# Row maxima as fp16 values of one DVE instruction, in a planned four-layer attention and MoE kernel

## Chip, cores and metric
The kernel runs on one core of a Trainium2 chip. The metric is device time of one launch in microseconds (us), the median of several runs. The engines are named as in the profile: PE (TensorE, matrix products), DVE (VectorE), ACT (ScalarE), POOL (GpSimd) and SP (SyncE, which issues the DMAs).

## What is computed
Input is x, 16 batches of 128 tokens of width 128, and a context of 77 tokens for each batch. Four layers follow one another, each behind a layer norm:

```python
x = x + softmax(ln(x) @ ctx^T) @ ctx                       # A: one head
x = x + attention(ln(x) @ mixed weights, 16 heads) @ Wo    # B: top-2 of 4 experts mix Wq, Wk, Wv per batch; bias bo
x = x + cross_attention(ln(x), ctx, 16 heads, rope) @ Wo   # C
y = h + ln(causal_attention(h, 16 heads)); h = ln(x)       # D
x = x + y + ln(top-2 of 8 experts' MLP(y), 128 -> 512 -> 128)
```

For this case only the softmax of B, C and D matters. For each head and each query row the kernel takes the row's maximum off the scores before the exponential. Any number may be taken off a row, since numerator and denominator of the softmax are scaled alike: it only has to lie near the maximum.

## The kernel before, in words
Two batches make a job, so there are 8 jobs. Five lanes (0 to 4) carry a job each through A, B, C and D; lanes 0 to 2 carry a second one. "Lane" 5 is the MoE of all jobs, one after another (16 pieces of two hidden blocks each), and lane 6 the preparation of the weights (`split`, `part`: fp32 weights into high and low fp16 halves by ACT and DVE). A job is a fixed list of steps (`way`, L82). The string `ORDER` (L113) names the lane whose next step comes next, 836 steps in all, and `TAKEN` (L126) the PSUM bank (of 8) that each use takes, so both fix one common order for all engines: each engine walks through the same list `STEPS`, does its own part of every step, and waits on semaphores. An engine never passes over a step that waits.

The steps around the change, for each job and each of the layers B, C, D (24 times in all):
- `stack`: PE spreads Q and K, three banks are copied out by ACT (L846) and one by DVE (L1081).
- `M` 0 and 1 (one for each batch of the job): PE computes the scores with queries in rows (L656) into four banks (four heads each); DVE reduces each bank to four negated maxima (L1088, four instructions per step, 192 in all) into the fp32 tile `negmax`, and counts `s_mred`. The reduce is also what frees the bank.
- behind `M` 1, DVE waits for its own reduces (L1091), copies `negmax` into slot 0 of the fp16 tile `m8` (L1092, linked: it waits for its end), and writes the remainder `negmax - m8[...,0]` into slot 1 (L1093), which counts `s_m8`. `m8` has 8 slots per head, the other six are zero.
- `mt`: PE waits for `s_m8` (L583) and transposes `m8` (L586); ACT copies the result into `mT` (L810).
- `E` 0 and 1: PE computes the scores again with keys in rows; ahead of the product Q times K it adds the maxima by a product of `mT` with a 0/1 matrix, `two` (L649), whose rows pick slots 0 and 1. ACT takes the exponential (L863).
- `PV`: PE applies the probabilities (L670).

The helper `link` (L896) makes DVE wait for the end of one instruction. Other names that occur: `B.mix` (L530) is the product that mixes the expert weights of layer B, `A.o` the last product of layer A (L551) with DVE's scaled addition (L975), `MoE` lines are L743 to L745 and L681 to L694 on PE, L889 on ACT, L1108 on DVE and L1202 on POOL.

Of the kernel before, what the change touches and what calls it, by code (L numbers as in the profile page):

```python
# [10 lines left out]
ALU = mybir.AluOpType  # L11
# [70 lines left out]
def way(lane):  # L82
# [28 lines left out]


ORDER = (  # L113
    "0101033240310241030120210421040201424164063101066602010204264616401201043321104021302021430602012032"
    "1104261010230410212014340162213140201324010124310144010210304342021340132061231023042130101313411032"
    "1340213012431004321310200413240320410343210232011022535125355114535525410553512450150135205125550154"
    "5305024515532535051052550135501203512404155052241500035542153052554253105523550352143152541050253341"
    "0520152153042551054514215505521055355245103555415432505152524505502135253102305542550521233503155421"
    "2350155215215532055215345452515024525003515551250515454250501205055245054250251450155510520025554025"
    "5105254515522145505250525515205150552551251510522500155521215025015015525255015255521555555015102552"  # L120
    "5555511555251521555255551552155555512515551251552515255555255525555552552555555255255525555555255525"
    "555555555555555555555555555555555555"
)


TAKEN = (  # L126
    "0123456701234657012346571023645710236547102536247513062475134067253407125347012653467503412670543126"
    "7051423670514627054126370514263571406235714056231406523154702631457024635704263157024637102543671025"
    "3741625137425160374265013765041367504163275064130275413027541630725416037251462053174260351432605143"
    "7206513472106347021643567024153670461753046157230461735041273504123650413650416752416572346572347615"  # L130
    "2476152047561340576415736241572431056743107564307562043750621437502143750421650734165047316054173265"
    "4127634127643154273652706432573065417301675041256370142563720164357126435172437521367521607526170562"
    "3105623410562314576213456724135704213570542713615427615402615401276354012603514267315462715246751240"
    "6753240165324601572430157420315764031567036105326107536410753624106725431625043762504372504367251367"
    "2153604125364017236401523614057361540726135460721354072134702516370251763425076342517603251476032175"
    "6032175460213745620173462051374260513746201534760213"
)


# [48 lines left out]
def build(nc, x, ctx, turned, pack, rows, half, w1, w2, b2, out):  # L188
    with ExitStack() as stack:
# [6 lines left out]
        def per_lane(make, name, *a):  # L196
            return [make(f"{name}{s}", *a) for s in range(LANES)]
# [58 lines left out]
        hl = per_lane(sb, "hl", [128, 4, W], F16)  # L256
        qk = per_lane(sb, "qk", [128, 2, NT, W], F16)
        val = per_lane(sb, "val", [128, SPS * NH // 2, PAIR])
        negmax = per_lane(sb, "negmax", [128, SPS, NH])
        m8 = per_lane(sb, "m8", [128, SPS, NH, 8], F16)  # L260
        mT = [t[:, 0, :] for t in hl]

# [53 lines left out]
        s_mixed = per_lane(sem, "s_mixed")  # L316
        s_hi = per_lane(sem, "s_hi")
        s_hl = per_lane(sem, "s_hl")
        s_m8 = per_lane(sem, "s_m8")
        s_bias = per_lane(sem, "s_bias")  # L320
        s_qkf = per_lane(sem, "s_qkf")
        s_hlC = per_lane(sem, "s_hlC")
# [32 lines left out]
        def layer(g, L):  # L355
            return turn(LAYERS, g, L)
# [152 lines left out]
        def _(pe):  # L509
# [8 lines left out]
            def hop_step(g, st):  # L518
# [26 lines left out]
                elif h == "A.pT":  # L545
                    for i in range(SPS):
                        last = pe.transpose(o[0:NKC, i * T:(i + 1) * T], pA[s][:, i, :], ident)
                elif h == "A.o":
                    pe.wait_ge(s_ctx[s], 32 * (g + 1))
                    for i in range(SPS):  # L550
                        last = mm(o[:, i * D:(i + 1) * D], pAT[s][:, i * T:(i + 1) * T], cin[s][:, i, :],  # L551
                                  start=True, stop=True)
                elif h == "C.k":
                    mm(o[:, 0:SPS * NKC], P("wk"), ctxT[s][:], start=True, stop=True)
                    last = mm(o[:, 256:256 + SPS * NKC], P("wkp"), ctxT[s][:], start=True, stop=True)
                elif h == "C.v":
                    for i in range(SPS):
                        last = mm(o[0:NKC, i * D:(i + 1) * D], ctxT[s][:, i * NKC:(i + 1) * NKC], P("wv"),
                                  start=True, stop=True)
                elif h == "B.hid":  # L560
                    last = mm(o[:, 0:SPS], P("wg1"), pooled[s][:], start=True, stop=True)
                elif h == "B.lg":
                    for i in range(SPS):
                        last = mm(o[:, i * E0:(i + 1) * E0], hidw[s][:, i, :], P("wg2"), start=True, stop=True)
                elif h == "B.qk":
                    for n in range(2):
                        for i in range(SPS):
                            last = mm(o[:, n * W + i * T:n * W + (i + 1) * T], wc[s][:, i, n * D:(n + 1) * D],
                                      xnT[s][:, i * T:(i + 1) * T], start=True, stop=True)
                elif h == "B.v":  # L570
                    for i in range(SPS):
                        last = mm(o[:, i * D:(i + 1) * D], xnT[s][:, i * T:(i + 1) * T],
                                  wc[s][:, i, 2 * D:3 * D], start=True, stop=True)
                elif h in ("C.q", "D.qk"):
                    a, b = ("wq", "wqp") if h == "C.q" else ("dq", "dk")
                    mm(o[:, 0:W], P(a), xnT[s][:], start=True, stop=True)
                    last = mm(o[:, W:2 * W], P(b), xnT[s][:], start=True, stop=True)
                elif h == "D.v":
                    for i in range(SPS):
                        last = mm(o[:, i * D:(i + 1) * D], xnT[s][:, i * T:(i + 1) * T], P("dv"),  # L580
                                  start=True, stop=True)
                elif h.endswith("mt"):
                    pe.wait_ge(s_m8[s], layer(g, h[0]))  # L583
                    half_bank = o[:].bitcast(F16)
                    for i in range(SPS):
                        last = pe.transpose(half_bank[:, i * T:(i + 1) * T],  # L586
                                            m8[s][:, i, :, :].rearrange("p h e -> p (h e)"), ident16)
                elif h.endswith("pt"):
                    for n in range(2 * SPS):
                        last = pe.transpose(o[:, n * T:(n + 1) * T], po[s][:, n * T:(n + 1) * T], ident)  # L590
                elif h.endswith("oT"):
                    for i in range(SPS):
                        last = pe.transpose(o[:, i * T:(i + 1) * T], on[s][:, i, :], ident)
                elif h.endswith("wo"):
                    for i in range(SPS):
                        last = mm(o[:, i * D:(i + 1) * D], oT[s][:, i * T:(i + 1) * T],  # L596
                                  P("wo0" if h[0] == "B" else "wo1"), start=True, stop=True)
                elif h == "D.yT":
                    pe.wait_ge(s_y[s], g + 1)
                    for i in range(SPS):  # L600
                        last = pe.transpose(o[:, i * T:(i + 1) * T], y[s][:, i, :], ident)
                elif h == "D.lg":
                    for i in range(SPS):
                        last = mm(o[:, i * E1:(i + 1) * E1], yT[s][:, i * T:(i + 1) * T], P("gate"),
                                  start=True, stop=True)
                elif h == "D.cT":
                    pe.wait_ge(s_comb[s], g + 1)
                    last = pe.transpose(o[0:SPS * E1, 0:T], comb[s][:].rearrange("p i e -> p (i e)"), ident)
# [284 lines left out]
        def _(dve):  # L893
# [141 lines left out]
            for g, st in STEPS:  # L1035
# [47 lines left out]
                elif kind == "M":  # L1083
# [1 line left out]
                    nk, n = KEYS[L], NUMBER[g, st]  # L1085
                    dve.wait_ge(s_mfull, n + 1)
                    for q in range(NQ):
                        dve.tensor_reduce(negmax[s][:, i, NT * q:NT * (q + 1)], bank(g, st, q)[:, 0:NT * nk].rearrange(  # L1088
                            "p (t k) -> p t k", t=NT), X_AXIS, ALU.max, negate=True).then_inc(s_mred, 1)
                    if i == SPS - 1:  # L1090
                        dve.wait_ge(s_mred, NQ * (n + 1))  # L1091
                        link(dve.tensor_copy(m8[s][:, :, :, 0], negmax[s][:]))  # L1092
                        dve.tensor_tensor(m8[s][:, :, :, 1], negmax[s][:], m8[s][:, :, :, 0], ALU.subtract  # L1093
                                          ).then_inc(s_m8[s], 1)
                elif kind == "split":
                    piece = part_of_w1(st[2])
                    dve.wait_ge(s_w1hi, st[2] + 1)
# [210 lines left out]
```

## Time and profile before

| | |
|---|---|
| median of 3 runs | 484.89 us (484.7 to 485.55) |
| the profiled execution, whole time | 483.96 us |
| its span, first to last instruction | 481.8 us |
| mean granted TensorE clock | 0.980 |
| PE busy | 441.4 us (92%), 7733 products |
| DVE busy | 353.5 us (73%), 1089 instructions |
| ACT busy | 367.0 us (76%) |
| POOL busy | 236.4 us (49%) |

An engine's busy time is an average over stages, so the tables by stretch of time say more: the opening up to 34 us (loads, layers A), attention alone up to 150 us, attention and MoE side by side up to 420 us, and the last two MoE jobs. The chain of waits is the list of pieces that ended last, followed back from the end: what is on it was waited for.

### The profile page before, as it was taken

How to read it: one execution, taken by the hardware profiler on the slowest of the kernel's cores; microseconds unless marked ns; L12 is line 12 of the kernel's file. 1: busy time of each engine (PE TensorE's matmuls, PEld its weight loads, DVE VectorE, ACT ScalarE, POOL GpSimd, SP SyncE). 2: the span in 40 equal slices, each digit the busy share in tenths (PEclk: the TensorE clock that was granted, in tenths of full speed). 3: DMA queues.
4: the chain of work that ended last, by engine and by line, in shares of the span. 5: the costliest groups of instructions: out<-in, count | busy, mean ns of one | idle time of the engine just before them, and what ended most of it. 6: DMA issues, size and time to landing. Idle time of an engine off the chain costs nothing.

```text
span 481.8 us, 18999 instructions
## 1 busy us (share of the span) xinstructions
PE 441.4 (92%) x7733; PEld 365.5 (76%) x7733; DVE 353.5 (73%) x1089; ACT 367.0 (76%) x910; POOL 236.4 (49%) x512
## 2 busy tenths in 40 slices
PE   7769888888889999999999999999999999999793
PEld 5536566666667888787888788898798888789693
DVE  3589999888897767697976885769836939456663
ACT  5777788797898887987779778887796586576452
POOL 6763241123226673658454455556535665766402
PEclk8978999999999999999999999999999999999997
DMA  6930000000000000000000000000000000000000
GB/s 193 380 142 1 9 3 10 9 3 3 3 3 14 3 14 2 14 3 7 9 14 3 4 1 3 14 3 1 3 15 2 1 14 2 3 12 1 12 2 12
DMA packets 7949, 11.46 MB, mean 24 GB/s; under 512 B 600, under 2 KB 7224, under 8 KB 7480
## 3 DMA queue, kind: packets, MB, share of 16 engines
q1 hardware_dynamic: 7864, 10.24, 6.5%
q8 instruction: 63, 1.03, 0.9%
q14 instruction: 22, 0.18, 0.1%
HBM read 9.19 MB, written 1.05 MB: 21 GB/s over the span
## 4 chain that ended last, share of the span: by engine, by line
PE 60%; DVE 21%; POOL 9%; issue 4%; ACT 4%; SPq 1%; DMA 0%; POOLq 0%; DVEq 0%; ACTq 0%
PE bk L681 9%; DVE negmax L1088 8%; PE bk L670 6%; PE bk L743 5%; PE bk L690 5%; PE bk L745 4%; PE bk L744 4%; PE bk L656 3%; PE bk L694 3%; PE bk L649 2%; ACT w1f L863 2%; PE bk L626 2%; PE bk L642 2%; PE bk L590 1%; PE bk L596 1%
## 5 line engine op out<-in xcount | busy, mean ns | idle before, releaser
L889 ACT ACTIVATE hT<-bk,pk 128x256 f32<-128x256 f32 x256 | 107.4, 484 | 29.8 <-PE bk L745 29.3
L863 ACT ACTIVATE w1f<-bk 128x512 f32<-128x512 f32 (+1 forms) x192 | 98.8, 601 | 22.4 <-PE bk L656 21.6
L1202 POOL TENSOR_TENSOR w2f<-hT,w2f 128x256 f16<-128x256 f32 x112 | 75.4, 680 | 77.7 <-DVE w2f L1108 77.6
L1088 DVE TENSOR_REDUCE negmax<-bk 128x4 f32<-128x512 f32 (+1 forms) x192 | 105.1, 609 | 10.2 <-PE bk L656 9.6
L681 PE MATMUL bk<-w2f,hT 128*128 128x128 f32 x512 | 79.3, 277 | 0.9 <-ACT hT L889 0.9
L743 PE MATMUL bk<-yhi,w1hi 128*128 128x256 f16 x256 | 70.2, 274 | 0.2 <-DVE qk L1081 0.2
L745 PE MATMUL bk<-yhi,w1lo 128*128 128x256 f16 x256 | 69.8, 273 | 0.0
L744 PE MATMUL bk<-ylo,w1hi 128*128 128x256 f16 x256 | 69.8, 273 | 0.0
L681 PEld LDWEIGHTS bk<-w2f,hT 128*128 128x128 f32 x512 | 67.2, 191 | 3.3 <-ACT hT L889 1.1
L1108 DVE CAST w2f<-hT 128x256 f16<-128x256 f32 x128 | 43.3, 343 | 32.9 <-ACT hT L889 31.8
L670 PE MATMUL bk<-w1f,val 128*32 128x128 f32 (+1 forms) x1536 | 51.5, 275 | 4.5 <-ACT w1f L863 4.5
L656 PE MATMUL bk<-qk 32*128 32x128 f16 (+2 forms) x1536 | 45.4, 213 | 6.1 <-DVE negmax L1088 1.6
L670 PEld LDWEIGHTS bk<-w1f,val 128*32 128x32 f32 (+1 forms) x1536 | 39.4, 109 | 12.0 <-ACT w1f L863 7.0
L656 PEld LDWEIGHTS bk<-qk 32*128 32x128 f16 (+1 forms) x1536 | 32.7, 97 | 13.1 <-issue 9.2
L1019 DVE SCALAR_TENSOR_TENSOR acc<-bk,comb,acc 128x128 f32<-128x128 f32 x128 | 38.3, 340 | 5.7 <-PE bk L694 5.5
L690 PE MATMUL bk<-w2hi,w2f 128*128 128x128 f16 x256 | 42.3, 219 | 0.0
L846 ACT ACTIVATE qk<-bk 128x512 f16<-128x512 f32 x72 | 37.9, 607 | 3.9 <-PE bk L626 3.7
L1137 POOL TENSOR_SCALAR shift<-mv 128x2 f32<-128x2 f32 x40 | 9.4, 235 | 62.7 <-DVE mv L1029 61.1
L694 PE MATMUL bk<-w2hi,w2f 128*128 128x128 f16 x256 | 35.3, 219 | 0.4 <-POOL w2f L1202 0.2
L690 PE MATMUL bk<-w2f 128*128 128x128 f16 x192 | 31.7, 219 | 0.0
L743 PEld LDWEIGHTS bk<-yhi,w1hi 128*128 128x128 f16 x256 | 25.3, 99 | 7.5 <-issue 3.0
L1139 POOL TENSOR_TENSOR rstd<-ve,neghalf 128x2 f32<-128x2 f32 x40 | 28.7, 718 | 3.3
(164 smaller groups left out, 981.9 us busy)
## 6 DMA issues: line engine op xcount, KB each, us to landing
w1f<-in_w SPq DMA_DIRECT2D x1, 2048.0 KB, 14.5
w2f<-in_w SPq DMA_DIRECT2D x1, 2048.0 KB, 17.2
pk<-in_pack SPq DMA_DIRECT2D x1, 1690.0 KB, 7.9
xin<-in_x SPq DMA_DIRECT2D x8, 128.0 KB, 2.4
out<-outb SPq DMA_DIRECT2D x8, 128.0 KB, 1.8
ctxT<-in_turned SPq DMA_DIRECT2D x8, 77.0 KB
cin<-in_ctx SPq DMA_DIRECT2D x8, 77.0 KB
hf<-in_half SPq DMA_DIRECT2D x1, 416.0 KB, 10.1
```

What stands on the lines that cost most here:

```text
L656: last = mm(o, qs if q_first else ks, ks if q_first else qs, start=q_first and L != "D", stop=L != "D" or t == NT - 1)
L670: last = mm(o[32 * t:32 * t + 32, (2 * i + a) * T:(2 * i + a + 1) * T], val[s][0:nk, m, SHIFT * r:SHIFT * r + 32], probs[0:nk, ring(n, q), ...
L681: last = mm(o[:, i * D:(i + 1) * D], hT[:, k % HRING, i * T:(i + 1) * T], w2f[:, k, :], start=c == 0 and i == 0, stop=False, skip_group_ch ...
L690: mm(o[:, i * D:(i + 1) * D], hi[:, i * T:(i + 1) * T], w, start=False, stop=False, skip_group_check=True)
L694: last = mm(o[:, i * D:(i + 1) * D], lo[:, i * T:(i + 1) * T], w2hi[:, k // 2, :], start=False, stop=c == CH - 1, skip_group_check=True)
L743: mm(o[:, m * W:(m + 1) * W], hi, yhi[s][:], start=True, stop=False)
L744: mm(o[:, m * W:(m + 1) * W], hi, ylo[s][:], start=False, stop=False)
L745: last = mm(o[:, m * W:(m + 1) * W], lo, yhi[s][:], start=False, stop=True)
L863: act.activation(probs[0:nk, ring(n, q), :], bank(g, st, q)[0:nk, :], ACT.Exp, scale=SCALE[L]).then_inc(s_exp, 1)
L889: act.activation(hT[:, k % HRING, :], bank(g, st)[:, m * W:(m + 1) * W], ACT.Relu, bias=P("b1")[:, k:k + 1]).then_inc(s_relu, 1)
L1088: dve.tensor_reduce(negmax[s][:, i, NT * q:NT * (q + 1)], bank(g, st, q)[:, 0:NT * nk].rearrange("p (t k) -> p t k", t=NT), X_AXIS, ALU.ma ...
L1202: pool.tensor_tensor(hlo(u), hT[:, k % HRING, :], hhi(u), ALU.subtract).then_inc(s_hlo, 1)
```

## The change
1. The reduce (L1088) writes its negated maxima as fp16 straight into slot 0 of `m8`.
2. `negmax`, the wait at L1091, the copy L1092, the subtraction L1093 and the semaphore `s_m8` go.
3. PE's transpose waits on `s_mred` for the four reduces of `M` 1.
4. `two` picks slot 0 alone. Shapes and number of the products stay as they are.
5. `ORDER` and `TAKEN` are other strings: the same 836 steps in another common order, with other banks. 580 of the steps have another position in the list, 740 of the 836 lie within 3 places of where they were and 14 are moved by more than 8. The largest move is `A.o` of lane 3, from place 72 to 38, ahead of `B.mix` of lane 0 (place 40 before, 42 after). The first `A.xT` steps go from lane order 0, 3, 1, 2, 4 to 0, 1, 2, 3, 4. The MoE jobs start at places 252, 344, 445, 543, 625, 700, 755, 800 before and 253, 349, 449, 544, 626, 700, 755, 800 after.

```diff
 ORDER = (
-    "0101033240310241030120210421040201424164063101066602010204264616401201043321104021302021430602012032"
+    "0102301010342102431020310421040120341434260610106660210400662641420101024123104021020324103020102321"
...
-        negmax = per_lane(sb, "negmax", [128, SPS, NH])
...
-        s_m8 = per_lane(sem, "s_m8")
...
                 elif h.endswith("mt"):
-                    pe.wait_ge(s_m8[s], layer(g, h[0]))
+                    pe.wait_ge(s_mred, NQ * (NUMBER[g, ("M", s, h[0], SPS - 1)] + 1))
...
                     for q in range(NQ):
-                        dve.tensor_reduce(negmax[s][:, i, NT * q:NT * (q + 1)], bank(g, st, q)[:, 0:NT * nk].rearrange(
+                        dve.tensor_reduce(m8[s][:, i, NT * q:NT * (q + 1), 0], bank(g, st, q)[:, 0:NT * nk].rearrange(
                             "p (t k) -> p t k", t=NT), X_AXIS, ALU.max, negate=True).then_inc(s_mred, 1)
-                    if i == SPS - 1:
-                        dve.wait_ge(s_mred, NQ * (n + 1))
-                        link(dve.tensor_copy(m8[s][:, :, :, 0], negmax[s][:]))
-                        dve.tensor_tensor(m8[s][:, :, :, 1], negmax[s][:], m8[s][:, :, :, 0], ALU.subtract
-                                          ).then_inc(s_m8[s], 1)
...
-        two[(rows_ // 8 % 4 == t) & (rows_ % 8 < 2), t] = 1.0
+        two[(rows_ // 8 % 4 == t) & (rows_ % 8 < 1), t] = 1.0
```

## Rows read from the trace of the kernel before

**Rows 1.** Busy time of each engine by stretch (start:end, length in us).
```profile
core 0: us, PE busy (x) PEld busy (x) DVE busy (x) ACT busy (x) POOL busy (x), PEclk, DMA share, GB/s
34.00:80.00 46.00, 39.47 (x754) 27.52 (x757) 43.62 (x128) 37.69 (x94) 15.02 (x43) 0.94 0.02 6
80.00:150.00 70.00, 59.44 (x1472) 44.58 (x1468) 57.80 (x152) 59.41 (x136) 19.25 (x48) 1.00 0.02 6
150.00:420.00 270.00, 266.66 (x4780) 228.99 (x4776) 199.02 (x625) 214.03 (x530) 151.97 (x308) 1.00 0.02 6
420.00:481.00 61.00, 50.25 (x557) 45.96 (x555) 33.62 (x107) 33.08 (x82) 25.85 (x48) 0.96 0.03 8
```
**Rows 2.** The page's part 4, shares of the chain that ended last, by engine.
```profile
PE 60%; DVE 21%; POOL 9%; issue 4%; ACT 4%; SPq 1%; DMA 0%; POOLq 0%; DVEq 0%; ACTq 0%
```
**Rows 3.** Groups of DVE by line and shape: busy us, mean ns | idle before.
```profile
L1088 DVE TENSOR_REDUCE negmax<-bk 128x4 f32<-128x512 f32 x128 | 79.2, 680 | 5.0 <-PE bk L656 4.6
L1088 DVE TENSOR_REDUCE negmax<-bk 128x4 f32<-128x308 f32 x64 | 25.9, 468 | 5.2 <-PE bk L656 5.0
L1093 DVE TENSOR_TENSOR m<-negmax,m 128x32 f16<-128x32 f32 x24 | 7.3, 304 | 0.8
L1092 DVE CAST m<-negmax 128x32 f16<-128x32 f32 x24 | 6.3, 262 | 0.8
L914 DVE COPY lg<-bk 128x16 f32<-128x16 f32 x8 | 1.4, 170 | 1.3 <-PE bk L604 1.1
```
**Rows 4.** L1092 alone, by stretch: busy us and count.
```profile
34.00:80.00 46.00, 0.96 (x4) 0.94 0.02 6
80.00:150.00 70.00, 1.44 (x6) 1.00 0.02 6
150.00:420.00 270.00, 3.90 (x14) 1.00 0.02 6
```
**Rows 5.** The chain's pieces in order of time (start, us): two of the pairs.
```profile
34.88 4.79 DVE negmax L1088 x8
39.67 0.02 issue
39.69 0.25 DVE m L1092
39.94 0.02 issue
39.97 0.30 DVE m L1093
40.27 1.72 DVE w1lo L1098 x3
...
65.46 0.25 DVE m L1092
65.71 0.03 issue
65.73 0.04 DVE m L1093
65.77 0.10 issue
65.87 0.59 DVE w2f L1103
```
**Rows 6.** DVE in order of time around one pair (start, us).
```profile
117.72 2.48 DVE L1088 TENSOR_REDUCE negmax<-bk 128x4 f32<-128x512 f32 x4 [0.98 <-PE bk L656]
120.24 0.24 DVE L1092 CAST m<-negmax 128x32 f16<-128x32 f32 x1
120.52 0.30 DVE L1093 TENSOR_TENSOR m<-negmax,m 128x32 f16<-128x32 f32 x1
120.65 0.68 DVE L1081 CAST qk<-bk 128x512 f16<-128x512 f32 x1
```
**Rows 7.** L1088 alone, by stretch: busy us and count.
```profile
34.00:80.00 46.00, 18.64 (x34) 0.94 0.02 6
80.00:150.00 70.00, 26.16 (x50) 1.00 0.02 6
```
**Rows 8.** `B.mix` of lane 0 on PE, at the lower clock.
```profile
24.06 2.23 PE L530 MATMUL bk<-pk,qk 128*32 128x387 f32 x16 [0.25 <-DVE qk L940]
```
**Rows 9.** The same group of another lane on the chain, at full clock.
```profile
191.62 1.51 PE bk L530 x16
```

## What the change is forecast to do

> **What bounds the kernel now.** I read the table by stretch first, because the page's 92% for PE hides two regimes [rows 1]. From 34 to 80 us DVE is busy 43.62 of 46 us (95%) and PE leaves 46 - 39.47 = 6.5 us idle. From 80 to 150 us DVE (57.80 of 70) and ACT (59.41) are both near 84%, and PE leaves 10.6 us idle: there the three engines hand work round and none has much slack. From 150 to 420 us PE is busy 266.66 of 270 us, so it alone bounds that stretch and leaves 3.3 us. In the last 61 us no attention runs at all. So DVE work is worth something up to 150 us, where PE could give back at most 6.5 + 10.6 = 17.1 us, and next to nothing behind it. Second I read the chain of waits: PE is 60% of it and DVE 21% [rows 2]. Third, its pieces one by one, to see how often the two removed instructions themselves lie on it.
>
> **Part 1: copy and subtraction go.** They take 0.262 and 0.304 us on average, 24 times each, 13.6 us of DVE's 353.5 us [rows 3]. What a pair holds DVE for is better read from neighbours: the reduces end at 117.72 + 2.48 = 120.20 us, and the next instruction starts at 120.65 [rows 6]. That is 0.45 us, and since the next instruction starts 0.18 us before the unlinked subtraction ends (120.82), it would also overlap the last reduce by something like 0.08 to 0.18 us. I take 0.53 us for a pair. Ten of the pairs lie before 150 us (4 and 6) and 14 behind [rows 4].
> - Pairs on the chain before 150 us: there are five (40, 57, 66, 120 and 138 us). Two cost their full 0.60 us (39.67 to 40.27 [rows 5], and the one at 120 us in the same form), three only 0.43, as from 65.44 to 65.87, because the chain goes on before the subtraction has ended [rows 5]. 2 x 0.60 + 3 x 0.43 = 2.5 us.
> - The other five before 150 us are off the chain but lie on an engine that is 83 to 95% busy. All of them would be 5 x 0.53 = 2.7 us, none 0. I take a third, 0.9 us: ACT, at 82 to 85% in the same stretches, comes next when DVE gets room, and it loses no instruction.
> - Of the 14 later ones three lie on the chain (163, 185 and 210 us). PE is idle 3.3 us in 270 there, so the 14 x 0.53 = 7.4 us are covered by PE's own MoE products. 0.3 us, with bounds 0 and 3 x 0.43 = 1.3.
>
> A page of the Trainium skill speaks against so much. "VectorE: DVE Perf Modes", section "The TRN2 errata", gives an SBUF-to-SBUF instruction as 58 cycles plus its elements at 0.96 GHz; for 32 elements that is an estimate of 0.09 us, 0.19 for a pair. By it the ten pairs would be 1.9 us and not 5.3. The rows disagree (0.24 to 0.30 us for each instruction), and the measurement is what I use.
>
> **Part 2: the reduce writes fp16, eight slots apart.** No reduce in this trace writes fp16, so its price is bounded. Below: 512 elements take 680 ns and 308 take 468 [rows 3], that is 1.04 ns per element read. Four outputs can't shorten this, so no gain. Above: the strided fp16 copy of 32 elements takes 262 ns and a plain copy of 16 takes 170 [rows 3], 5.8 ns for each further element where 1.04 would be the plain rate; 4.7 ns too much, times 4 outputs, is 19 ns per reduce. With 34 + 50 = 84 reduces from 34 to 150 us [rows 7] the bounds are 0 and 1.6 us. I take 0.3: the reduce spends its time on input and a write of four values has the next bank's elements to hide behind.
>
> **Part 3: the waits.** PE's transpose now waits for the last reduce, which ends 0.5 to 0.6 us earlier than the subtraction did. Behind that wait stands the rest of PE's list. Before, PE hardly stood there, since other steps are placed between `M` 1 and `mt`; I book nothing beyond part 1. DVE's wait for itself (L1091) goes, and is in the 0.45 us. The removal of row 1 from `two` changes data only: 0. SP's and POOL's parts of the steps are untouched.
>
> **Part 4: the new order.** The trace can't show it. The frame is kept: the MoE jobs stand within 5 places of where they were, and in the PE-bound stretch a swap costs only if PE has to wait on it. In the opening, `A.o` of lane 3 with its DVE work (a scaled addition of 0.61 us and a reciprocal of about 0.15) comes ahead of lane 0's `B.mix`, so out of the stretch in which DVE is 95% busy: up to 0.75 us gained. Against that it stands in PE's and DVE's list ahead of the first `M`, on which all lanes depend. `B.mix` started 0.25 us after waiting for DVE [rows 8], so there is little slack, and up to 1 us may be lost. Elsewhere bounds of about 2 us to both sides are fair, an eighth of the 17.1 us of idle PE. I take 0.
>
> **The sum.** 2.5 + 0.9 + 0.3 - 0.3 + 0 = 3.4 us, made against the profiled execution: 483.96 - 3.4 = 480.56. The median of the runs stands 0.93 us above that execution (484.89), so I forecast 481.5 us.
>
> **The rivals.**
> - *All of it comes.* DVE alone sets the pace up to 150 us, ten pairs count in full (5.3 us), the later chain pairs too (1.3): 484.89 - 6.6 = 478.3 us. For it: DVE at 95%. Against: ACT at 84% from 80 us on.
> - *ACT or the chain through PE takes over.* Only the chain pairs of the saturated stretch up to 80 us count (0.60 + 2 x 0.43 = 1.5 us), less 0.3 for the write: 1.2 us, 483.7 us. For it: from 80 us on the chain's shares of PE, ACT and DVE are mixed.
> - *The gain is eaten.* The fp16 write costs its upper 1.6 us and the first `M` comes 1 to 2 us later by the new opening: 3.7 - 1.6 - 2 = about 0, 484.9 us. This is also the case in which the change doesn't do what it says, since DVE's time for maxima would hardly fall.
> - *Slower, by TensorE's clock.* PE ran `B.mix` of lane 0 in 2.23 us and later groups of the kind in 1.51 [rows 8, 9]; the mean clock from 34 to 80 us is 0.94 [rows 1], which means part of that stretch ran at 1.2 instead of 2.4 GHz, after thin work on PE. There the chain was on DVE, so it cost little. If the new opening leaves PE thin for longer and the lower level reaches into dense PE work, each us at it does half a us of work. 12 us of that are 6 us lost: 484.89 - 3.4 + 6 = 487.5 us. It decides from 7 us of such time on, where it has eaten the 3.4.
>
> **How the numbers follow.** Chances: the forecast 0.46 (its own range 480.3 to 482.7), all of it 0.12, ACT takes over 0.17, the gain eaten 0.11, the clock (with any other loss by the order) 0.14. A measurement of this kernel can tell about 0.2%, 1 us, from no change. The first three are faster by more than that: 0.75, the fourth is the same: 0.11, the last is slower: 0.14. The range reaches from the full relief, 478.3, to 485.5, a little beyond the eaten gain, and leaves out the clock case and the ends.
>
> **What would show it.** Right: DVE's busy time from 34 to 150 us falls by about 5 us for the same steps, the first MoE product comes about 3 us earlier, and from there on PE is as dense as before, so that the end moves by the same 3 us. The reduces' means tell part 2 at once: 680 and 468 ns, or up to 20 more. In the clock rival the granted clock from 34 to 80 us is under 0.94. The forecast is wrong if PE's idle time before 150 us does not fall, or if the gain of the first 150 us is given back at a wait of PE behind it, which would be the order's doing.

## The result, and the profile after

The changed kernel has a median of 483.5 us (482.77 to 485.15, 13 runs), the kernel before 484.89 us beside it: ratio 0.9972, 95% interval 0.9960 to 0.9983. So it gains 1.4 us, less than half of the 3.4 us forecast. Its profiled execution took 482.99 us, with a span of 481.2 us and a granted clock of 0.979. Below, each ratio is against runs of the kernel before made beside the run in question, and a gain in us is worked out from the ratio; the medians alone give gains up to 0.7 us off.

From the page of the changed kernel, busy time by engine and then the chain that ended last by engine:

```profile
PE 440.6 (92%) x7733; PEld 366.5 (76%) x7733; DVE 344.0 (71%) x1041; ACT 366.3 (76%) x910; POOL 236.2 (49%) x512
PE 66%; DVE 15%; POOL 7%; ACT 5%; issue 4%; SPq 1%; DMA 0%; POOLq 0%; DVEq 0%; ACTq 0%
```

DVE lost its 48 instructions and 9.5 us of busy time, and its share of the chain fell from the 21% of [rows 2] to 15%. PE took that share over: 60% to 66%. DVE's maxima by shape in the changed kernel (the line has moved from L1088 to L1086), as in [rows 3]:

```profile
L1086 DVE TENSOR_REDUCE m<-bk 128x4 f16<-128x512 f32 x128 | 79.5, 688 | 6.1 <-PE bk L654 5.6
L1086 DVE TENSOR_REDUCE m<-bk 128x4 f16<-128x308 f32 x64 | 26.0, 475 | 3.2 <-PE bk L654 3.1
```

The strided fp16 write costs 8 and 7 ns for each reduce (680 and 468 before), where 0 to 19 had been allowed. The busy time of each engine by stretch in the changed kernel, as in [rows 1]:

```profile
core 0: us, PE busy (x) PEld busy (x) DVE busy (x) ACT busy (x) POOL busy (x), PEclk, DMA share, GB/s
34.00:80.00 46.00, 38.51 (x745) 26.68 (x745) 41.49 (x116) 37.31 (x95) 15.39 (x44) 0.93 0.02 6
80.00:150.00 70.00, 59.82 (x1494) 44.93 (x1482) 56.70 (x141) 60.58 (x138) 19.80 (x49) 1.00 0.02 6
150.00:420.00 270.00, 266.14 (x4781) 228.79 (x4778) 192.32 (x597) 214.41 (x531) 151.15 (x309) 1.00 0.02 6
420.00:481.00 61.00, 50.21 (x558) 46.09 (x557) 33.61 (x105) 32.41 (x80) 26.52 (x48) 0.97 0.03 8
```

DVE's time from 34 to 150 us fell from 101.4 to 98.2 us. PE's idle time there was 17.1 us and is now 7.49 + 10.18 = 17.7 us. The prediction had named just that as its failure: PE's idle time before 150 us did not fall. Fixed stretches of time hold slightly different steps in each profile, so a few tenths of a us in such rows say little.

How the runs below are read. The opening differs from one execution of a program to the next (by 1.4 us between three profiles of the changed instructions in the old order, by 1.7 between three of the changed kernel), and so do PE's stretches at the lower clock in it. So beside the whole times I use a distance inside one profile: from ACT's first exponential of the step `E` 1 of lane 0 in layer B (place 79 of both orders, near 48 us) to ACT's first row of the last MoE job (near 450 us). I call it the middle. The first of the 24 pairs, at 40 us, lies ahead of it. The two ends of it in the kernel before, then in the changed kernel (start us, us, engine, line):

```profile
47.39 1.58 ACT L863 ACTIVATE w1f<-bk 128x512 f32<-128x512 f32 x3
451.01 0.39 ACT L882 ACTIVATE acc<-bk 128x256 f32<-128x256 f32 x1
```
```profile
48.64 1.09 ACT L861 ACTIVATE w1f<-bk 128x512 f32<-128x512 f32 x2
450.45 0.38 ACT L880 ACTIVATE acc<-bk 128x256 f32<-128x256 f32 x1
```

The middle is 403.6 us before and 401.8 us after: 1.8 us gained. The first of the two rows is 1.25 us later in the changed kernel, which gives most of it back in these two executions.

### The profile page after: what moved, and what is told of

It is laid out like the page before. It is cut to its first block, busy times and chain, and to the rows that moved or that the text cites. A ratio compares the mean times of both kernels' runs of the same rounds, so it can differ in the third digit from the quotient of the medians.

```text
span 481.2 us, 18956 instructions
## 1 busy us (share of the span) xinstructions
PE 440.6 (92%) x7733; PEld 366.5 (76%) x7733; DVE 344.0 (71%) x1041; ACT 366.3 (76%) x910; POOL 236.2 (49%) x512
## 4 chain that ended last, share of the span: by engine, by line
PE 66%; DVE 15%; POOL 7%; ACT 5%; issue 4%; SPq 1%; DMA 0%; POOLq 0%; DVEq 0%; ACTq 0%
PE bk L679 9%; PE bk L668 7%; PE bk L741 5%; PE bk L743 5%; PE bk L742 5%; PE bk L688 5%; DVE m L1086 4%; PE bk L654 3%; ACT w1f L861 3%; PE bk L692 3%; PE bk L647 2%; PE bk L624 2%; PE bk L588 2%; PE bk L528 2%; PE bk L594 2%
## 5 line engine op out<-in xcount | busy, mean ns | idle before, releaser
L1086 DVE TENSOR_REDUCE m<-bk 128x4 f16<-128x512 f32 (+1 forms) x192 | 105.4, 617 | 9.3 <-PE bk L654 8.7
L861 ACT ACTIVATE w1f<-bk 128x512 f32<-128x512 f32 (+1 forms) x192 | 98.8, 599 | 16.3 <-PE bk L654 15.6
```

Of the source, the lines that this page charges most:

```text
L861: act.activation(probs[0:nk, ring(n, q), :], bank(g, st, q)[0:nk, :], ACT.Exp, scale=SCALE[L]).then_inc(s_exp, 1)
L1086: dve.tensor_reduce(m8[s][:, i, NT * q:NT * (q + 1), 0], bank(g, st, q)[:, 0:NT * nk].rearrange("p (t k) -> p t k", t=NT), X_AXIS, ALU.max ...
```

## The experiments

### The instructions and the order apart

The changed instructions in the order of before (the same kernel three times, as `newcode_oldorder`, `newcode_oldorder_again` and `side_oldorder`), and the old instructions in the new order:

```diff
 # newcode_oldorder: the changed kernel
-ORDER, TAKEN = <strings of the changed kernel>
+ORDER, TAKEN = <strings of the kernel before>
 # oldcode_neworder: the kernel before
-ORDER, TAKEN = <strings of the kernel before>
+ORDER, TAKEN = <strings of the changed kernel>
```

> The changed instructions (fp16 maxima, no copy, no subtraction) in the order and banks of before. Theory 1 (the opening): taking the pairs away is worth the 3 us forecast, and the new order gives about 1.7 us of it back in its opening, where lane 0's B.mix started 1.55 us later than before in the two profiles. Then this runs 3.0 us faster than before, 481.9 us, ratio 0.993 to 0.995. Theory 2 (little was to be had): the pairs are worth only the 1.4 us measured, because ACT and PE take over, and the order is neutral. Then the ratio is 0.997.

> Copy and subtraction kept, only the common order and the banks are those of the change. Theory 1: slower than before by 1.5 to 2 us, ratio 1.003 to 1.004, first B.mix 1.5 us late. Theory 2: ratio 1.000 within 0.001.

Measured: 481.99 us, ratio 0.9945 (0.9927 to 0.9963), and 493.4 us, 1.0171 (1.0145 to 1.0197). The new instructions alone gain 2.7 us; the new order with the old instructions loses 8.3 us, which neither theory had expected. The first kernel was then measured again twice, and the changed kernel twice; the old instructions in the new order were measured once:

> Changed instructions in the old order once more, beside other runs of before. It gave 0.9945 (0.9927 to 0.9963) from 6 runs, while the kernels that mix the two orders gave 0.9989 and 0.9986. If the old order is really the better one for the new instructions: 0.993 to 0.996 again. If the order is neutral and the spread comes from the opening, whose clock differs from execution to execution: 0.997 to 0.998.

> The changed kernel once more, on the chip and beside the runs of before that the three others of this call share, as their reference. Ratio 0.997. If the 1.3 us between it and the same instructions in the old order (0.9945) is real, it stays above 0.996.

> Changed instructions, old order and banks, on the same chip as the next one. If the order costs as read from separate chips: 0.993 to 0.995. From lane 0's second exponential of layer B to the start of the last MoE job 401.1 us, as in the two profiles so far.

> The changed kernel on the same chip: 0.997, 1.0 to 1.7 us slower than the one beside it, of which 0.7 us lie between lane 0's second exponential and the last MoE job (401.8 us in the one undisturbed profile) and the rest before it. If the difference was one of chips: both the same within 0.5 us.

```
                            median us   ratio    95% interval
newcode_oldorder_again      482.24      0.9932   0.9916 to 0.9948
side_oldorder               482.40      0.9938   0.9921 to 0.9955
after_again                 483.07      0.9976   0.9959 to 0.9994
side_after                  483.39      0.9969   0.9953 to 0.9986
```

`side_oldorder` and `side_after` ran on the same chip, side by side: 1.0 us apart by the medians, 1.5 us by the ratios. The mean of the three ratios of either kernel is 0.9938 and 0.9972, 1.6 us apart. So the removal is worth about 3 us, near the 3.4 of the sum, and the new order takes 1.0 to 1.6 us of that back. The three best medians of any kernel here are those of the changed instructions in the old order. Order and banks were always exchanged together, so "the new order" stands for both.

The cleanest pair of profiles is the kernel before and `newcode_oldorder_again`, because their stretches at the lower clock start at the same places (8.5 and 8.8, 22.2 and 22.5, 32.4 and 32.7 us). The spans are 481.8 and 479.6 us. The stretches of `newcode_oldorder_again`, and the ends of its middle (401.1 us):

```profile
34.00:80.00 46.00, 39.92 (x768) 27.75 (x767) 42.68 (x121) 37.67 (x94) 15.81 (x45) 0.94 0.02 6
80.00:150.00 70.00, 59.52 (x1491) 45.17 (x1479) 55.83 (x141) 59.88 (x136) 19.11 (x48) 1.00 0.02 6
150.00:420.00 270.00, 266.78 (x4783) 229.04 (x4776) 192.13 (x595) 214.72 (x532) 152.33 (x311) 1.00 0.02 6
...
47.72 1.08 ACT L861 ACTIVATE w1f<-bk 128x512 f32<-128x512 f32 x2
448.86 0.38 ACT L880 ACTIVATE acc<-bk 128x256 f32<-128x256 f32 x1
```

PE does 0.45 + 0.08 us more by 150 us than in [rows 1], though DVE was relieved of 2.9 us in those stretches. It is on the way behind 150 us, at the starts of the MoE jobs (the table below), that the rest shows. The pair at 40 us, one of the two booked at their full 0.60 us, can be followed here. DVE's reduces ahead of it end at 39.66 us before and 40.00 without it, 0.34 us later; the first exponential of `E` 0 starts at 43.44 and 43.76 us, 0.32 later. So its removal had brought nothing by then.

### Which of the 24 pairs paid

`PAIRS` lists the steps that keep the old form; `first10_gone` keeps the last 14 pairs, `last14_gone` the first ten. Both are the kernel before in the old order. `double_pair` is the kernel before with each pair issued twice, PE still waiting for the last.

```diff
+PAIRS = [(g, st[1], st[2]) for g, st in STEPS if st[0] == "M" and st[3] == SPS - 1][10:]   # last14_gone: [:10]
...
+                        to = negmax[s][:, i, NT * q:NT * (q + 1)] if (g, s, L) in PAIRS else m8[s][:, i, NT * q:NT * (q + 1), 0]
+                        dve.tensor_reduce(to, bank(
...
-                    if i == SPS - 1:
+                    if i == SPS - 1 and (g, s, L) in PAIRS:
```
```diff
+                        link(dve.tensor_copy(m8[s][:, :, :, 0], negmax[s][:]))
+                        link(dve.tensor_tensor(m8[s][:, :, :, 1], negmax[s][:], m8[s][:, :, :, 0], ALU.subtract))
                         link(dve.tensor_copy(m8[s][:, :, :, 0], negmax[s][:]))
```

> The old order, fp16 maxima without copy and subtraction for the ten pairs before 150 us, the old form for the other 14. Forecast by the prediction's terms: 3.4 less 0.3 for the later ones, 3.1 us; scaled to the 2.7 us that all 24 gave in this order: 2.4 us, ratio 0.995. If the later pairs matter as much each (24 alike): 1.1 us, ratio 0.9977.

> The old order, the ten pairs before 150 us kept, the 14 later ones without copy and subtraction. The run with the first ten gone gave 1.0 us (0.9979). The prediction's term for the later ones is 0.3 us, ratio 0.9994. If the 24 are worth more than the first ten because of the later ones: 1 us or more, 0.998.

> Before, with copy and subtraction done twice each (24 times 0.60 us more on DVE, 14.4 us, 10 of the 24 before 150 us). It measures what a pair is worth with nothing else changed. Theory 1: before 150 us most of it is paid, 3 to 5 us slower, ratio 1.006 to 1.010. Theory 2: about 1.5 us, 1.003.

Measured: `first10_gone` 483.24 us, 0.9979 (0.9967 to 0.9991), 1.0 us gained; `last14_gone` 483.23 us, 0.9952 (0.9938 to 0.9967), 2.3 us gained; `double_pair` 494.11 us, 1.0193 (1.0171 to 1.0214), 9.4 us lost. Worked out of the profiles, the start of MoE jobs behind the start of the middle, in us (the last column is the middle itself):

```
MoE job                    0       1       2       3       5       7
before                   101.6   149.6   201.7   255.3   340.5   403.6
first10_gone             100.5   148.5   200.6   254.1   339.2   402.4
last14_gone              101.7   149.3   201.4   254.7   339.5   402.5
newcode_oldorder_again   100.6   148.0   200.2   253.4   338.2   401.1
changed kernel           100.9   150.5   200.5   254.3   338.8   401.8
double_pair              106.3   155.9   209.1   263.6   349.2   412.8
```

The first ten pairs (nine of them inside the middle) bring 1.1 us by the first MoE job and hold it to the end (1.2). The last fourteen bring nothing by then and collect 1.1 us on the way, in a stretch in which PE is over 98% busy. Together they make 2.3 us of the 2.5 in the table's fourth row. The whole times agree for the first ten (1.0 us) and are higher for the last fourteen (2.3 us, interval 1.6 to 3.0, from five runs). One profile and five runs differ here, and nothing measured narrows it.

The way up is another matter than the way down. `double_pair` adds about as much DVE work as the change removes (14.4 and 13.6 us, though the added pair waits for both of its ends, so it holds DVE for 0.6 us where the removed one held it for 0.45) and loses 9.2 us in the middle, of which 4.7 before the first MoE job. Theory 1 had 3 to 5 us for the whole. Its stretches at 34 to 80 and 80 to 150 us:

```profile
34.00:80.00 46.00, 37.55 (x708) 26.44 (x711) 43.44 (x127) 35.93 (x90) 14.55 (x41) 0.94 0.02 6
80.00:150.00 70.00, 57.45 (x1400) 42.41 (x1392) 60.00 (x158) 57.16 (x131) 15.99 (x41) 1.00 0.02 4
```

PE and ACT each do 1.8 to 2.3 us less than in [rows 1] in either stretch, while DVE stays at 94% in the first and rises to 86% in the second. Added work of DVE is paid nearly in full before the first MoE job (4.7 us for the nine added pairs inside the middle, 5.4 us); work removed there gave 1.1 us for the same nine. The last fourteen left their mark in PE's row for 150 to 420 us, here in `last14_gone`:

```profile
150.00:420.00 270.00, 267.58 (x4802) 229.58 (x4801) 194.24 (x601) 214.18 (x531) 152.27 (x309) 1.00 0.03 7
```

PE's idle time there is 2.4 us instead of the 3.3 of [rows 1]. Since a fixed stretch can mislead, the same from the start of the first MoE job to that of the last: PE is idle for 6.0 us before, 5.1 in `last14_gone` and 5.0 in `newcode_oldorder_again`. So 0.9 of the 1.1 us is time for which those pairs had held PE up.

### The wait of PE, or the time of DVE

Two kernels do the reduces the new way and let PE go on behind them, but DVE still issues a copy and a subtraction of the same shape into a tile that nobody reads.

```diff
 # the changed kernel, in the old order (oldorder_unwaited) or the new (neworder_unwaited)
+                    if i == SPS - 1:
+                        dve.wait_ge(s_mred, NQ * (n + 1))
+                        link(dve.tensor_copy(junk[:, :, :, 0], m8[s][:, :, :, 0]))
+                        dve.tensor_tensor(junk[:, :, :, 1], m8[s][:, :, :, 0], junk[:, :, :, 0], ALU.subtract)
```

> Changed instructions in the old order, with a copy and a subtraction of the old size on DVE that nobody waits for. In the new order this cost 6 us against the changed kernel, in the old one taking the whole pair away gave 1 to 2.7 us. Theory: the old order has room for the pair, so 1 to 2 us slower than without it, 0.998 to 1.000 of before. Rival: DVE time costs the same in either order, 6 us, 1.008.

> The changed kernel, with a copy and a subtraction of the old size put back on DVE behind each last reduce, into a tile that nobody reads, while PE goes on from the reduces. It keeps what the pair occupies DVE for and leaves out that PE waits for it. The old pair costs 8 us in the new order. Theory occupancy: DVE's later steps come late, 6 to 8 us slower than the changed kernel, 1.010 to 1.015. Theory waiting: PE stands at the transpose for the pair, so without that wait at most 2 us are lost, 0.998 to 1.001.

Measured: 485.41 us, 1.0004 (0.9991 to 1.0018), and 489.55 us, 1.0103 (1.0081 to 1.0125). DVE's groups of the two unread instructions in `oldorder_unwaited`, and the ends of its middle (403.6 us, the same as before):

```profile
L1092 DVE TENSOR_TENSOR junk<-m,junk 128x32 f16<-128x32 f16 x24 | 7.3, 303 | 0.8
L1091 DVE COPY junk<-m 128x32 f16<-128x32 f16 x24 | 6.3, 263 | 0.8
...
48.57 1.09 ACT L862 ACTIVATE w1f<-bk 128x512 f32<-128x512 f32 x2
452.12 0.38 ACT L881 ACTIVATE acc<-bk 128x256 f32<-128x256 f32 x1
```

They cost what the real ones did in [rows 3], and with them alone the whole gain is gone. So what the change gains in the old order is time of DVE, for its next instruction, and not the half microsecond by which PE's transpose may start sooner.

In the new order the same unread pairs cost far more. The ends of the middle in `neworder_unwaited` (408.0 us), then in `oldcode_neworder` (409.7 us):

```profile
49.09 1.08 ACT L862 ACTIVATE w1f<-bk 128x512 f32<-128x512 f32 x2
457.05 0.38 ACT L881 ACTIVATE acc<-bk 128x256 f32<-128x256 f32 x1
```
```profile
48.97 1.57 ACT L863 ACTIVATE w1f<-bk 128x512 f32<-128x512 f32 x3
458.63 0.39 ACT L882 ACTIVATE acc<-bk 128x256 f32<-128x256 f32 x1
```

Against the 401.8 us of the changed kernel DVE's time is 6.2 us and PE's wait another 1.7, each from one profile. The same 24 pairs are worth 2.5 us in one order and 7.9 in the other. The excess isn't in one place: of the unread pairs' 6.2 us 2.6 have come by the first MoE job and 3.6 behind it, where the old order has 0.9 and 1.6. Which steps of the new order make it so was not found.

### Where the order costs

Strings cut at place 73, where both orders have done the same steps. The cut lies between the exponentials of `E` 0 of lane 0 (place 70) and those of `E` 1 (place 79), which open the middle: old opening with the new rest (twice), and the new opening with the old rest.

```diff
 # newcode_oldopening, oldopening_again: the changed kernel
+ORDER, TAKEN = old_order[:73] + new_order[73:], old_taken[:57] + new_taken[57:]
 # newopening_oldrest: the changed kernel
+ORDER, TAKEN = new_order[:73] + old_order[73:], new_taken[:57] + old_taken[57:]
```

> The changed kernel with the first 73 steps and their banks in the old order, the other 763 in the new one. Theory 1, with the loss lying in the opening: 1.5 to 2 us faster than the changed kernel, 481.8 us, ratio to before 0.993 to 0.994. If the order loses, but behind the opening: like the changed kernel, 0.997, though B.mix of lane 0 starts as early as before. Theory 2: 0.997.

> Changed instructions, first 73 steps of the new order, the other 763 of the old one. The mirror of the run with the old opening, which was 0.9989 and so against an opening that costs. If the new opening loses 1.5 us: 0.998. If the new order loses behind its opening: like the old order throughout, 0.9945, or better.

> First 73 steps in the old order, the rest in the new one, once more. Theory: behind lane 0's second exponential of layer B it takes the same 434 us as the others, and the 0.9989 came from the opening, by the clock: then the opening again has more or longer lower-clock stretches than that of the old order, and if those vary by chance the ratio may come out anywhere from 0.994 to 0.999. Rival: the joint of the two orders costs, then it is 0.9989 again with the loss between 40 and 60 us.

Measured: 484.38 us, 0.9989 (0.9974 to 1.0003); 484.17 us, 0.9986 (0.9973 to 0.9999); 483.56 us, 0.9979 (0.9966 to 0.9992). All three are slower than the old order whole and none is faster than the new order whole, so the halves don't add up: the seam costs something by itself, and the cut can't say in which half the order's loss lies.

The seam's cost can be read. From the first exponential of `E` 0 to that of `E` 1 the old order takes 3.95 us in all nine of its profiles and the new one 4.12 to 4.16 in eight, but the cut orders take 5.05, 5.18 and 5.04 (in the order above). In between stands the `stack` of lane 1. The exponentials of `E` 0 and the products of this `stack` on PE, in `newcode_oldorder_again`, in the changed kernel, in `newcode_oldopening` and in `newopening_oldrest`:

```profile
43.76 2.06 ACT L861 ACTIVATE w1f<-bk 128x512 f32<-128x512 f32 x4 [0.26 <-PE bk L654]
44.72 0.62 PE L624 MATMUL bk<-hl,hf 32*128 32x256 f16 x16
...
44.49 2.06 ACT L861 ACTIVATE w1f<-bk 128x512 f32<-128x512 f32 x4
45.76 0.62 PE L624 MATMUL bk<-hl,hf 32*128 32x256 f16 x16 [0.35 <-DVE lg L910]
...
46.03 2.06 ACT L861 ACTIVATE w1f<-bk 128x512 f32<-128x512 f32 x4 [0.26 <-PE bk L654]
48.20 0.62 PE L624 MATMUL bk<-hl,hf 32*128 32x256 f16 x16 [1.14 <-ACT w1f L861]
...
44.46 2.04 ACT L861 ACTIVATE w1f<-bk 128x512 f32<-128x512 f32 x4
46.76 0.62 PE L624 MATMUL bk<-hl,hf 32*128 32x256 f16 x16 [1.48 <-ACT w1f L861]
```

In both whole orders `TAKEN` gives this `stack` one bank of `E` 0, that of its first exponential. The cut strings give it the bank of the fourth and last one, and PE stands 1.14 and 1.48 us for it. So joining two sound orders cost 1 us through the banks.

It also makes the middle a poor measure for the cut orders, since the middle starts behind that wait. It is 401.1, 400.9 and 401.3 us in them, as with the old order (401.1 and twice 401.2), against 401.8, 402.1 and 401.9 us in the profiles of the new order whole without lower clock in the middle (the third is `lane3_behind_mix`, below). Counted from `E` 0 instead, ahead of the seam, the old order takes 405.1 us in all three profiles, the new one 406.0, 406.3 and 406.0, and the cut ones 406.1, 406.1 and 406.3. So about 1.0 us of the new order's loss lies behind `E` 0, 0.6 to 0.8 of it before the first MoE job, and the cut orders don't tell which half brings it.

### The opening: a memset beside DVE

In the new order POOL's clearing of `val` for lane 4 follows sooner. From the changed kernel, POOL, DVE and PE ahead of `B.mix` of lane 0 (start us, us, engine, line):

```profile
23.18 0.95 POOL L1163 MEMSET val<- 128x1024 f32 x1
24.30 1.14 DVE L938 TENSOR_SCALAR qk<-pk,gsel,lmax 128x32 f32<-128x32 f32 x2
24.43 0.95 POOL L1163 MEMSET val<- 128x1024 f32 x1
24.72 0.72 DVE L971 RECIPROCAL rinvA<-sumA 128x2 f32<-128x2 f32 x1
...
25.58 1.51 PE L528 MATMUL bk<-pk,qk 128*32 128x387 f32 x16 [1.11 <-DVE qk L938]
```

And from `newcode_oldorder_again`:

```profile
22.63 0.95 POOL L1163 MEMSET val<- 128x1024 f32 x1
23.75 0.51 DVE L938 TENSOR_SCALAR qk<-pk,gsel,lmax 128x32 f32<-128x32 f32 x2
24.41 2.22 PE L528 MATMUL bk<-pk,qk 128*32 128x387 f32 x16 [0.22 <-DVE qk L938]
24.85 0.13 DVE L971 RECIPROCAL rinvA<-sumA 128x2 f32<-128x2 f32 x1
```

With the memset beside them DVE's two scalings take 1.14 us, not 0.51, and the reciprocal 0.72 us, not 0.13; both end at 25.44 us, 0.06 us behind the memset's end (24.43 + 0.95). PE waits 1.11 us for them instead of 0.22. Two experiments move the memset: `memset4_later` puts lane 4's at its `B.xT` in the new order; `oldorder_memset3_early` makes lane 3's follow lane 4's at once in the old order, so that it stands beside the scalings there. A third puts `A.pT` and `A.o` of lane 3 behind `B.mix` of lane 0.

The Trainium skill's page "SBUF — State Buffer", section "SBUF: two separate sides", says that GpSimd and DVE share one pair of SBUF ports, and that between a GpSimd instruction and a DVE instruction in a two-port mode whichever starts first holds the pair for its whole instruction while the other is blocked. The rows agree in that DVE's instructions end just behind the memset. They don't show the rule of who comes first: by their starts the scalings began 0.13 us ahead of the memset (24.30 and 24.43 us) and lost all the same, and starts on POOL are rough. Nor does a row tell whether the scalings ran in such a mode.

```diff
 # memset4_later: the changed kernel
-                elif kind == "hop" and st[2] == "A.pT" and g == 0:
+                elif kind == "hop" and st[2] == ("B.xT" if s == 4 else "A.pT") and g == 0:
 # oldorder_memset3_early: the changed instructions, old order
+                elif kind == "hop" and st[2] == "A.pT" and g == 0 and s != 3:
+                    for s in ((4, 3) if s == 4 else (s,)):
 # lane3_behind_mix: the changed kernel
-ORDER: ... 3:A.pT (place 34) ... 3:A.o (place 38) ... 0:B.mix (place 42)
+ORDER: ... 0:B.mix, 3:A.pT, 3:A.o, with their banks
```

> The changed kernel, with POOL's memset of lane 4's value tile done at that lane's B.xT instead of its A.pT, so that it is not beside DVE's scalings for lane 0's B.mix. Theory collision: L938's two take 0.51 us again and not 1.14, B.mix of lane 0 starts about 1.1 us earlier, and the runs are 0.6 to 1.2 us faster than the changed kernel, 0.995 to 0.996 of before. Rival: the loss is in the steps of lane 3 that PE and DVE do ahead of B.mix, then it stays at 0.9974.

> Changed instructions in the old order, but POOL does the memset of lane 3's value tile directly behind that of lane 4, as in the new order. Theory collision: L938's two take 1.14 us, B.mix comes 0.6 us later or more, and of the 3.0 us gain 0.6 to 1.2 go, 0.995 to 0.9965. Rival: 0.9938 as without it.

> The changed kernel with A.pT and A.o of lane 3 put directly behind B.mix of lane 0, two moved characters in the order and their banks with them. Theory collision: lane 3's memset goes with its A.pT, lane 4's comes earlier, the scalings take 0.51 us; B.mix starts 1 us or more earlier, but lane 3's steps now stand ahead of B.hid and B.qk: 0.995 to 0.997. If the place of lane 3's A.o on PE and DVE costs by itself, this one is faster than the run with only the memset moved.

Measured: 483.79 us, 0.9980 (0.9963 to 0.9997); 483.06 us, 0.9967 (0.9950 to 0.9985); 484.06 us, 0.9991 (0.9976 to 1.0006). The rows of `memset4_later`, then of `oldorder_memset3_early`:

```profile
24.42 0.51 DVE L938 TENSOR_SCALAR qk<-pk,gsel,lmax 128x32 f32<-128x32 f32 x2
25.07 1.51 PE L528 MATMUL bk<-pk,qk 128*32 128x387 f32 x16 [0.47 <-DVE qk L938]
```
```profile
23.69 1.14 DVE L938 TENSOR_SCALAR qk<-pk,gsel,lmax 128x32 f32<-128x32 f32 x2
23.82 0.95 POOL L1164 MEMSET val<- 128x1024 f32 x1
24.98 2.81 PE L528 MATMUL bk<-pk,qk 128*32 128x387 f32 x16 [1.17 <-DVE qk L938]
```

The collision itself is thus shown both ways: it goes when the memset goes, and comes when the memset comes. It goes in `lane3_behind_mix` too, where the scalings take 0.51 us and `B.mix` starts at 24.72 us, 0.9 us earlier than in the changed kernel. Its price in the whole time is not shown. Put into the old order it took 1.4 us (0.9967 against 0.9938, two intervals that just meet), which is as much as the new order costs; taken out of the new order it gave nothing back, in either kernel (0.9980 and 0.9991 against 0.9972). And it can't be what costs the 1.0 us behind `E` 0: from there on `oldorder_memset3_early` takes 405.1 us with the collision, as the old order without, and `lane3_behind_mix` 406.0 us without it, as the new order with it. So at most it bears on the opening.

### The clock

Lower-clock stretches at 1.2 instead of 2.4 GHz lie in every opening, 10 to 20 us in all, and differ between executions of one program. `after_filled` is the changed kernel with 28 products of the existing filler added, eight of them ahead of `B.mix` of lane 0:

```diff
                 if g == 0 and h in FILLED:
                     fill(o, 1)
+                elif g == 0 and s == 0 and h == "B.mix":
+                    fill(o, 8)
...
+                if NUMBER[g, st] == 0:
+                    fill(take_bank(pe, g, st), 12)
...
+                    if NUMBER[g, st] < 2:
+                        fill(take_bank(pe, g, st), 4)
```

> The changed kernel with 28 more filler products on PE in the waits of the first B.mix, stack and M steps, where every profile shows the clock at its lower level from about 31 to 41 us. Theory clock: that stretch goes or gets shorter, PE's later work in the opening is faster, and the runs are 1 to 1.5 us faster than the changed kernel, 0.994 to 0.995, with less spread. Rival: the chain of the opening runs over DVE, the fillers stand in front of work, 0 to 1 us slower, 0.998 to 1.000.

Measured: 483.35 us, 0.9961 (0.9949 to 0.9974). That is a little faster than the changed kernel's own 0.9969 to 0.9976, but the intervals overlap. Its lower-clock time before the start of the middle was 10.2 us, against 17.1 in the changed kernel, and yet the middle started at 49.2 us, not sooner (48.2 to 49.9 in the three profiles of the changed kernel). This doesn't show that the clock sets no pace there, since the 28 products take time themselves. Profiles of one program rather point to a price: the changed kernel reached the middle at 48.2, 48.6 and 49.9 us with 13.7, 17.1 and 20.5 us at the lower clock, and the twins `oldopening_again` and `newcode_oldopening` at 49.5 and 51.1 us with 13.7 and 20.5. The changed instructions in the old order don't follow the total so well (47.7 and 49.2 us with 13.7, 49.1 with 20.5). So what the lower clock costs in the opening stays open. What it costs where PE is dense is seen in the profiled execution of `after_again`, 487.27 us. Its granted clock in two stretches with lower-clock time (us from the start; PE busy; PEclk):

```profile
76.00:82.00 6.00, 5.75 (x102) 0.72 0.07 16
151.00:156.00 5.00, 4.74 (x62) 0.66 0.10 30
```

The changed kernel's own profile shows 1.00 in both. The two stretches together are 6.8 us at the lower clock, and the middle is 404.8 us instead of 401.8: 3.0 us.

## Why the prediction was off

The forecast was 481.5 us, the result 483.5 us, inside the range (478.3 to 485.5) and faster as thought, but with a gain of 1.4 instead of 3.4 us. Of the 2.0 us that are missing the new order took 1.0 to 1.6; the rest is what the removal brought less than the sum had. The signs that the prediction had named for itself failed: DVE's time from 34 to 150 us fell by 3.2 us and not by 5, the first MoE job started at 149.5 us and not about 3 us ahead of the 149.0 of before, and PE's idle time did not fall.

- **Part 1, the removal**: as a total it nearly held, and partly by luck. The sum without the order was 3.4 us, and the old order with the new instructions gains 2.7, 3.3 and 3.0 us in three measurements. Its split was wrong. "Pairs on the chain before 150 us" and the third of the others were put at 2.5 + 0.9 us; the first ten pairs brought 1.0 us (1.1 by the first MoE job). The step "two cost their full 0.60 us, three only 0.43" took a place on the chain for a gain: of the pair at 40 us nothing was left 4 us later. Growing the pairs did cost (4.7 us by the first MoE job in `double_pair`); on the way down PE and ACT, at 82 to 86%, are probably late next. That reading is the rival "ACT or the chain through PE takes over", whose 1.2 us fit the first ten pairs, but no run shows which wait takes over.
- **The later 14 pairs**: "covered by PE's own MoE products, 0.3 us". They brought 1.1 to 2.3 us. 98.8% busy did not mean that PE can't be held up: in `last14_gone` 0.9 us of PE's idle time went. This error and that of the first ten pairs cancelled.
- **Part 2, the fp16 write**: taken at 0.3 us with bounds 0 and 1.6. Measured 8 and 7 ns for each reduce, 84 times: 0.6 us of DVE's time. The upper bound of 19 ns had carried the strided CAST's price per element over to the reduce, which paid less than half of it.
- **Part 3, the waits**: booked at nothing, and right for the order of before: `oldorder_unwaited` lets PE go early and gains nothing. In the new order PE's wait for the pair is 1.7 us of the middle (409.7 against 408.0).
- **Part 4, the new order**: "I take 0", with bounds of 2 us. This is the step that failed. The sum put the order at nothing without a row for it, and it costs 1.0 to 1.6 us. About 1.0 us of it lies behind the first exponential of `E` 0 (406.0 to 406.3 against 405.1 us). For the opening, the middle starts at 48.4 us on average in eight profiles of kernels in the old order (47.4 to 49.2) and at 49.0 in seven of kernels in the new one (48.2 to 49.9), the cut orders and the moved memsets left out. 0.2 of these 0.6 us lie behind `E` 0 and are counted already; the other 0.4 us are less than the scatter within either set. "Up to 1 us may be lost" at `B.mix` had been seen, by way of the place in the list; what the rows show is POOL's memset beside DVE, which no step of the prediction had looked at. It isn't the loss behind `E` 0, and whether it costs anything in the opening is open (above).
- **The rival by TensorE's clock**: not what happened, since the kernel wasn't slower. Its sign, a granted clock under 0.94 from 34 to 80 us, did appear (0.93), but it tells nothing: the fastest kernel, the changed instructions in the old order, shows 0.91, 0.94 and 0.92.
- **The gain eaten**: nearest to the truth in its kind (the order eats it), and wrong in its size and in the fp16 write, for which it had 1.6 us.
- **Open**: which steps or banks of the new order cost the 1.0 us behind `E` 0 (steps and banks were never exchanged apart), why pairs cost three times as much in that order, and what the memset's collision and the lower clock cost in the opening.

## What to carry to other kernels

A place on the chain of waits is no price: here the first ten pairs, booked at 3.4 us from it, brought 1.0, with two further engines at 82 to 86% beside DVE. A fixed common order that came with the edit should be priced by running the edit in the old order: here that was the fastest kernel of all, by 1.0 to 1.6 us over the changed one. And a string of steps and banks can't be cut and joined to find a loss without looking at the seam: here the seam itself cost 1 us. A distance inside a profile that starts behind the seam hides that.

## What the runs showed of the hardware

- Two fp32 scalings of 128x32 by DVE take 0.51 us together, and 1.14 us beside POOL's memset of 128x1024 fp32 (0.95 us); a reciprocal of two elements, behind them, 0.13 and 0.72 us. Beside POOL's memset of 128x256 (0.31 us), which had started 0.11 us ahead of them in `memset4_later`, they stayed at 0.51 us.
- A reduce of one bank of 512 fp32 elements per row to four values costs 8 ns more when it writes them as fp16 eight slots apart: 688 and 680 ns.
- 6.8 us at the lower of TensorE's clock levels, in dense work, cost 3.0 us. In the opening 6.8 us more of it went with 1.6 us more between two profiles of one program (`oldopening_again` and `newcode_oldopening`), which doesn't show that it caused them.
